# Attention probabilities turned by VectorE and DRAM in place of TensorE transposes

## The edit

The four groups of transposes of a step and their PSUM evacuation go. VectorE turns each 32x32 square of a tile's probabilities in place after GpSimd's division, four DMAs store the tile to a DRAM scratch, and one loads it turned into `pT`. ScalarE makes the high half from there and GpSimd the low half (VectorE did). A partition of `pT` then holds one of 4 heads x 32 keys rather than 2 heads x 64 keys; the value rows `v_bd` are loaded in that grouping, by eight DMAs rather than four, and VectorE's shift writes the probabilities in it. Tile 2's scores go to the PSUM banks that the transposes used, and tile 3's scores come earlier. The next x is loaded by chunk. The orders on all engines change, in the setup too; the last block keeps its TensorE transposes, in the new grouping. The core of it:

```diff
...
+    p_scr = nc.dram_tensor("p_scr", (TILES, P, HEADS * KEYS), F32, kind="Internal").ap()
...
+        pT = pT_s[:, :, :, :].rearrange("p l j n -> p l (j n)").rearrange("p l (t i j b) -> p l t i j b", t=TILES, j=PAIRS, b=SQUARE)
...
+            def store_probs(st, d, t):
+
+                sp.wait_ge(p_turned, st.at(d, PART * (t + 1)))
+                for i in range(P // SQUARE):
+                    rows_i = slice(i * SQUARE, (i + 1) * SQUARE)
+                    sp.dma_start(p_scr[t, :, :].rearrange("(g k) (i n) -> i k g n", k=SQUARE, i=P // SQUARE)[i],
+                                 s[rows_i, t % S_BUFS, :].rearrange("k (g n) -> k g n", g=GROUP)).then_inc(p_out[t], 16)
+
+            def load_probs_T(st, d, t):
+
+                sp.wait_ge(p_out[t], 64 * (st.number(d) + 1))
+                if d:
+                    sp.wait_ge(av, st.at(0, PER_BLOCK))
+                sp.dma_start(pT[:, LO, t, :, :, :].rearrange("p i j b -> p (i j b)").bitcast(F32), p_scr[t, :, :]).then_inc(p_in[t], 16)
...
+            def load_x_chunk(st, c):
+                if st.has_next2:
+                    sp.wait_ge(h_sum, st.at(1, PART * (c + 1)))
+                    sp.dma_start(xf[:, c, :], xT[c * P:(c + 1) * P, st.rows(2, 0, BLOCK)]).then_inc(x_in[c], 16)
...
+                store_probs(st, 0, 1)
+                load_x_chunk(st, 0)
+                load_probs_T(st, 0, 1)
+                load_x_chunk(st, 1)
+                store_probs(st, 0, 2)
                 if new_batch_1:
                     sp.wait_ge(scores, st.at(0, PER_BLOCK))
                     load_k(st.batch(1))
+                load_x_chunk(st, 2)
+                load_probs_T(st, 0, 2)
+                if st.has_prev:
+                    store(st, -1, 0)
+                load_x_chunk(st, 3)
+                store_probs(st, 0, 3)
                 if new_batch_2:
                     sp.wait_ge(l0_proj, st.at(1, PER_BLOCK))
                     load_cw(st.batch(2))
-                if st.has_next2:
-                    sp.wait_ge(h_sum, st.at(1, PER_BLOCK))
-                    load_x(st.rows(2, 0, BLOCK))
-                for pair in ((0, 1), (2, 3)):
-                    if st.has_prev:
-                        for t in pair:
-                            store(st, -1, t)
-                    for t in pair:
-                        load_residual(st, t)
+                load_probs_T(st, 0, 3)
+                load_residual(st, 0)
+                if st.has_prev:
+                    store(st, -1, 1)
+                load_residual(st, 1)
                 if new_batch_1:
                     sp.wait_ge(av, st.at(0, PER_BLOCK))
                     load_v(st.batch(1))
-
+                if st.has_prev:
+                    store(st, -1, 2)
+                    store(st, -1, 3)
+                load_residual(st, 2)
+                load_residual(st, 3)
+                if not st.last_but_one:
+                    store_probs(st, 1, 0)
+                    load_probs_T(st, 1, 0)
+
+            store_probs(Step(0), 0, 0)
+            load_probs_T(Step(0), 0, 0)
...
             def attn_scores(st, d, t):
+
                 if t == 0:
                     pe.wait_ge(q_lo, st.at(d, PER_BLOCK))
                     pe.wait_ge(k_in, 16 * GROUP * (st.batch(d) + 1))
+                elif t == 1:
+                    pe.wait_ge(softmax_step, st.at(d, SUB))
+                elif t == 2:
+                    pe.wait_ge(p0T_copied, st.at(1, PER_BLOCK))
                 else:
-                    pe.wait_ge(softmax_step, st.at(d, PART * (t - 1) + SUB))
-                score_products(st, d, t, sc_banks)
+                    pe.wait_ge(softmax_step, st.at(d, PART + SUB))
+                score_products(st, d, t, pT_banks if t == 2 else sc_banks)
...
-            def probs_T(st, t):
-                pe.wait_ge(p_norm, st.at(0, PART * (t + 1)))
-
-                if t >= 1:
-                    pe.wait_ge(pT_lo, st.at(0, PART * t))
-                for j in range(PAIRS):
-                    mm = pe.transpose(pT_ps[:, j * P:(j + 1) * P], s[:, t % S_BUFS, j * P:(j + 1) * P], ident[:, :])
-                mm.then_inc(pT_done, PART)
...
                 banks = att6_ps if st.last_but_one else att_ps
                 for a in range(2):
-                    mm = split_products(banks[c], lambda l, k: v_bd[:, l, c, a, :], lambda l, k: pT_s[:, l, 2 * c + a, :],
+                    mm = split_products(by_square(banks[c]), lambda l, k: v_bd[:, l, c, a, :],
+                                        lambda l, k: pT[:, l, :, :, 2 * c + a, :].rearrange("p t i b -> p (t i) b"),
...
                     layer0_proj(st, 1, 0)
                     attn_scores(st, 0, 2)
                     layer0_proj(st, 1, 1)
-                probs_T(st, 0)
+                attn_scores(st, 0, 3)
                 layer0_proj(st, 1, 2)
-                attn_scores(st, 0, 3)
-                probs_T(st, 1)
                 layer0_proj(st, 1, 3)
                 if st.has_prev:
                     pe.wait_ge(r_sum, st.at(-1, PER_BLOCK))
                 queries(st, 1, (0, 1), (0, 1))
-                probs_T(st, 2)
                 queries(st, 1, (0, 1), (2, 3))
                 queries(st, 1, (2,), ks)
-                probs_T(st, 3)
                 queries(st, 1, (3,), ks)
...
             def probs_T_hi(st, t):
-                if t == 0 and not st.has_prev:
-                    act.wait_ge(v_scr_out, 16 * BATCHES)
-                act.wait_ge(pT_done, st.at(0, PART * (t + 1)))
-                act.copy(pT_s[:, HI, :, t * P:(t + 1) * P], pT_ps[:, :].rearrange("p (j n) -> p j n", j=PAIRS)).then_inc(pT_hi, PART)
+                act.wait_ge(p_in[t], st.at(0, PER_BLOCK))
+                act.copy(pT[:, HI, t, :, :, :], pT[:, LO, t, :, :, :].bitcast(F32)).then_inc(pT_hi, PART)
...
                 probs_T_hi(st, 0)
                 probs_exp(st, 0, 2)
                 tanh(st, 1, 1)
+                h_split(st, 1, 1)
+                probs_exp(st, 0, 3)
                 tanh(st, 1, 2)
-                h_split(st, 1, 1)
+                h_split(st, 1, 2)
                 probs_T_hi(st, 1)
-                h_split(st, 1, 2)
-                probs_exp(st, 0, 3)
                 tanh(st, 1, 3)
                 h_split(st, 1, 3)
                 if prev:
                     normalise(st, -1, 0)
+                    normalise(st, -1, 1)
                 probs_T_hi(st, 2)
-                if prev:
-                    normalise(st, -1, 1)
                 q_split(st, 1, 0)
                 q_split(st, 1, 1)
...
+            def by_place(t):
+
+                return s[:, t % S_BUFS, :].rearrange("p (g c n) -> p c g n", g=GROUP, c=CHUNKS)
...
-            def probs_T_lo(st, t):
-                dve.wait_ge(pT_hi, st.at(0, PART * (t + 1)))
-                hi = pT_s[:, HI, :, t * P:(t + 1) * P].bitcast(F32)
-                dve.tensor_tensor(pT_s[:, LO, :, t * P:(t + 1) * P], pT_ps[:, :].rearrange("p (j n) -> p j n", j=PAIRS), hi,
-                                  ALU.subtract).then_inc(pT_lo, PART)
+                dve.tensor_reduce(den[:, t, :], by_head(s[:, t % S_BUFS, :]), AX_X, ALU.add).then_inc(sum_step, SUM)
+                dve.wait_ge(sum_step, st.at(d, PART * t + SUM))
+                dve.reciprocal(rden[:, t, :], den[:, t, :]).then_inc(sum_step, RECIP - SUM)
+
+            def turn_probs(st, d, t):
+                dve.wait_ge(p_norm, st.at(d, PART * (t + 1)))
+                squares = s[:, t % S_BUFS, :].rearrange("p (j n) -> p j n", n=SQUARE)
+                dve.transpose(squares, squares).then_inc(p_turned, PART)
...
                 sums(st, 0, 1)
-                if st.has_prev:
-                    h_add(st, 1, 0)
+                h_add(st, 1, 0)
+                turn_probs(st, 0, 1)
                 shifted(st, 0, 2)
-                if not st.has_prev:
-                    h_add(st, 1, 0)
-                probs_T_lo(st, 0)
                 h_add(st, 1, 1)
+                shifted(st, 0, 3)
                 sums(st, 0, 2)
                 h_add(st, 1, 2)
-                shifted(st, 0, 3)
-                probs_T_lo(st, 1)
+                turn_probs(st, 0, 2)
+                sums(st, 0, 3)
                 h_add(st, 1, 3)
                 h_split_last(st, 1)
-                sums(st, 0, 3)
-                probs_T_lo(st, 2)
+                turn_probs(st, 0, 3)
                 q_split(st, 1, 0)
                 q_split(st, 1, 1)
                 turn(st, 1, 0)
+                turn(st, 1, 1)
                 q_split(st, 1, 2)
-                probs_T_lo(st, 3)
-                turn(st, 1, 1)
                 q_split(st, 1, 3)
...
                 sums(st, 1, 0)
+                turn_probs(st, 1, 0)
                 shifted(st, 1, 1)
...
+            def probs_T_lo(st, t):
+                pool.wait_ge(pT_hi, st.at(0, PART * (t + 1)))
+                pool.tensor_tensor(pT[:, LO, t, :, :, :], pT[:, LO, t, :, :, :].bitcast(F32), pT[:, HI, t, :, :, :].bitcast(F32),
```

(96 more changed lines are left out.)

56 lines of the change are left out of this document (28 added, 28 removed).

## The computation

```python
# layer 0, x: (4, 1024, 512), ctx: (4, 64, 512)
p0 = softmax(x @ ctx.T)                       # one head, 64 keys
h = tanh(concat([x, p0 @ ctx]) @ trans_W + trans_b) + x
# layer 1, 16 heads of 32 features
Q, K, V = split_heads(h @ Wq.T + bq), split_heads(ctx @ Wk.T + bk), split_heads(ctx @ Wv.T + bv)
p = softmax(Q @ K.T / sqrt(32))               # (4, 16, 1024, 64)
y = h + merge_heads(p @ V) @ Wo.T + bo
out = (y - mean(y)) / sqrt(var(y) + 1e-5) * gamma + beta
```

## The kernel as it stood

| | before |
|---|---|
| time, median of 3 runs | 475.38 us (474.43 to 476.31) |
| the profiled execution's own time | 474.13 us |
| its span | 472.3 us |
| TensorE matmuls busy | 452.4 us (96%) |
| VectorE busy | 363.2 us (77%) |
| ScalarE busy | 239.4 us (51%) |
| GpSimd busy | 234.0 us (50%) |
| TensorE's share of the chain that ended last | 83% |
| the transposes of the probabilities in that chain | 4% (line 529) |

### Its profile

How to read it: one execution, slowest core, us unless ns; L and a number is a source line. 1 busy time by engine, 2 the same in 40 slices (tenths; PEclk the granted TensorE clock), 3 DMA queues, 4 the chain that set the end, 5 groups by cost and what they waited for, 6 DMA issues and landing times.

```text
span 472.3 us, 7291 instructions
## 1 busy us (share of the span) xinstructions
PE 452.4 (96%) x2340; PEld 376.6 (80%) x2340; DVE 363.2 (77%) x525; ACT 239.4 (51%) x385; POOL 234.0 (50%) x229
## 2 busy tenths in 40 slices
PE   8899979999999999999999999999999999999990
PEld 7788867788887888878887888878887888888780
DVE  4885688768886798668886798758886798788977
ACT  6674354751469125861369225761369224765531
POOL 1231046241558418671458517671557616653576
PEclk9999999999999999999999999999999999999997
DMA  8999045613023350526014360526014260056013
GB/s 257 339 298 237 7 108 115 223 21 70 3 65 136 101 123 0 158 89 157 0 33 167 93 130 0 155 68 177 1 34 168 76 125 2 22 168 168 1 44 134
DMA packets 58268, 50.44 MB, mean 107 GB/s; under 512 B 23680, under 2 KB 40832, under 8 KB 58240
## 3 DMA queue, kind: packets, MB, share of 16 engines
q1 hardware_dynamic: 58240, 50.09, 37.9%
HBM read 28.58 MB, written 20.97 MB: 105 GB/s over the span
## 4 chain that ended last, share of the span: by engine, by line
PE 83%; DVE 7%; issue 3%; ACT 3%; DMA 1%; SPq 1%; POOL 0%; DVEq 0%; ACTq 0%; POOLq 0%
PE acc L408 29%; PE out_ps L408 28%; PE sc_ps L408 13%; PE pT_ps L529 4%; PE pT_ps L443 3%; PE acc L485 1%; PE acc L486 1%; DVE pT_s L1046 1%; DMA xf<-xT 1%; ACT pT_s L780 1%; PE pT_ps L408 1%; DVE xf L1195 1%; PE pT_ps L454 1%; PE pT_ps L616 1%; DVE hf L981 1%
## 5 line engine op out<-in xcount | busy, mean ns | idle before, releaser
L1310 POOL TENSOR_TENSOR s<-s,rden 128x1024 f32<-128x1024 f32 x28 | 58.1, 2077 | 129.2 <-DVE rden L1041 129.2
L408 PE MATMUL acc<-x_s,w_s 128*128 128x512 f32 x384 | 96.9, 400 | 0.0
L408 PE MATMUL out_ps<-wo_s,act_s 128*128 128x512 f32 x360 | 91.3, 399 | 0.5 <-DVE act_s L975 0.4
L408 PEld LDWEIGHTS acc<-x_s,w_s 128*128 128x128 f32 x384 | 71.1, 190 | 15.5
L408 PEld LDWEIGHTS out_ps<-wo_s,act_s 128*128 128x128 f32 x360 | 65.6, 188 | 14.5 <-issue 0.6
L774 ACT ACTIVATE s<-s 128x1024 f32<-128x1024 f32 x28 | 29.7, 1062 | 77.2 <-DVE s L1030 77.2
L408 PEld LDWEIGHTS sc_ps<-k_bd,q_s 128*128 128x128 f32 x360 | 46.9, 190 | 5.8 <-DVE s L1030 3.0
L408 PE MATMUL sc_ps<-k_bd,q_s 128*128 128x256 f32 x360 | 48.2, 283 | 2.6 <-DVE s L1030 2.6
L408 PE MATMUL out_ps<-act_s,wq_s 128*128 128x512 f32 x192 | 48.2, 399 | 0.3 <-DVE act_s L985 0.3
L408 PE MATMUL acc<-act_s,wq_s 128*128 128x512 f32 x192 | 47.9, 399 | 0.0
L1333 POOL TENSOR_TENSOR r<-r,bcast 128x512 f32<-128x512 f32 x28 | 36.5, 1304 | 21.8 <-ACT r L796 20.8
(11 more groups left out here) (166 smaller groups left out, 742.6 us busy)
## 6 DMA issues: line engine op xcount, KB each, us to landing
h_scr<-h_turn SPq DMA_DIRECT2D x32, 256.0 KB, 4.4
r<-h_scr SPq DMA_DIRECT2D x28, 256.0 KB, 2.7
out<-r SPq DMA_DIRECT2D x28, 256.0 KB, 2.0
xf<-xT SPq DMA_DIRECT2D x6, 1024.0 KB, 5.6
xf<-xT SPq DMA_DIRECT2D x8, 256.0 KB, 5.1
cw_b<-cw_scr SPq DMA_DIRECT2D x6, 256.0 KB, 4.0
hf<-w SPq DMA_DIRECT2D x4, 256.0 KB, 4.5
h_turn<-wkT SPq DMA_DIRECT2D x4, 256.0 KB, 6.4
```

What stands on the lines that cost most here:

```text
L408: mm = pe.matmul(out_ap, stat(a, k), mov(b, k), start=first and k == ks[0] and j == 0, stop=last and k == ks[-1] and j == 2)
L1310: pool.tensor_tensor(p, p, rden[:, t, :].unsqueeze(2).to_broadcast((P, HEADS, KEYS)), ALU.mult).then_inc(p_norm, PART)
```

## Forecast, written ahead of the run

TensorE, busy 96% of the span, was taken as the bound; 72 us for six steady steps, some 5 for the first, less 2 for setup, added 75 to 475: 550 us, between 505 and 580.

## On the chip

Change in run time: +26.4%.

The kernel became slower: 600.41 us (median of 4 runs, 597.43 to 603.38) against 474.91, a ratio of 1.264 (95% interval 1.258 to 1.269), or 125.5 us. The profiled execution has a span of 601.6 us against 472.3. On the page, TensorE's busy share fell from 96% to 77%, and GpSimd's busy time rose from 234.0 to 295.0 us.

What follows compares the result with a forecast made beforehand.

Steps and rivals of the forecast that it cites:

- the sum: Whole kernel: 72 us for six steady steps, some 5 for the first step, less 2 for setup; 75 us slower.
- what lies behind the first step: Six steady steps: each loses about 12 us net, 72 us together.
- the first step with the setup ahead of it: Start of the kernel: first step loses some 5 us, reordered setup gives back 2.
- VectorE's delay: VectorE, in order, waits about 2 us for a division at three turns, delaying chunk 3: 3 us added.
- the path behind the division: Tile 3 to attention: turn 1.1, store 4.4, load some 4, copy 1.0, subtraction 2.6 us; ready near 318, attention previously 309.45.
- A stall of some 9 us: TensorE's queries: chunk 2's low half ready at about 306.5, wanted at 297.4; some 9 us.
- the 3.2 us a step of transposes: TensorE: four groups of transposes leave each step, at 0.79 us each; saves 3.2 us a step, 22 over seven.

Runs made afterwards that it cites:

- the run with both orders mended: Against the changed kernel: chunk 2's low half and tile 3's division ahead of the first affine on GpSimd, two VectorE turns behind the shifts following them; 564.32 us.

## Review

### Why the prediction was wrong

**The main cause.** Attention needs all four tiles of probabilities, and the last of them, tile 3, reached it 18 us later in a step than before: attention started 49.0 us after the step's start, where it had been 30.9. A step grew from 53.5 to 71.8 us. In the step read here, 8.0 of the 18.1 us are tile 3's division by its sums, which came later because VectorE and, behind it, ScalarE and GpSimd were held up in their orders; 10.1 are the longer path from the division to attention, through a DRAM scratch in place of TensorE's transposes. Taken away one after the other, the parts gave: two of VectorE's turns and two of GpSimd's operations moved, 600.41 to 564.32 us; no wait for the store and the load, 546.21; feature chunks 2 and 3 ahead of tile 3, 547.50; GpSimd's affines (the layer norm's scale and shift) moved behind, 524.77; the subtractions back on VectorE, 512.98. That is 87.4 of the 125.5 us. The trip through DRAM was worth 18.1 us while GpSimd's queue still held tile 3 up, and 63.4 with that mended (512.98 without a wait for it, 576.39 with it), though there it took 13.1 us from the turn's end to ScalarE's copy and in the changed kernel 9.4. So the causes overlap on one path, and a price holds only for the order in which it was taken.

**The direction held, the size did not.** 550 us was forecast, between 505 and 580, and 600.41 came. Slower was forecast for the right place: attention was said to wait for tile 3. The profiled execution grew by 129.3 us where the sum had 75: what lies behind the first step cost 109.7 in place of 72, and the first step with the setup ahead of it 19.6 in place of 3. Within a step the forecast came to 11.6 us, 3 for VectorE's delay and 8.6 for the path behind the division; 8.0 and 10.1 were measured.

**The term that was too small is VectorE's delay.** The forecast took GpSimd's affine and tile 3's division at the times of the kernel before and added 3 us for VectorE's waits, which delay feature chunk 3. The division came 8.0 us late. These lines are VectorE's, of the kernel before and then of the changed one (steps that began at 278.54 and 353.18):

```profile
...
298.26 0.69 DVE L981 TENSOR_TENSOR hf<-hf,xf 128x512 f32<-128x512 f32 x1 [0.70 <-ACT hf L749]
...
301.63 0.25 DVE L1041 RECIPROCAL rden<-den 128x16 f32<-128x16 f32 x1
...
```

```profile
...
354.02 1.25 DVE L1110 STREAM_TRANSPOSE s<-s 128x1024 f32<-128x1024 f32 x1 [2.15 <-POOL s L1378]
...
365.00 1.25 DVE L1110 STREAM_TRANSPOSE s<-s 128x1024 f32<-128x1024 f32 x1 [1.87 <-POOL s L1378]
...
380.89 0.25 DVE L1105 RECIPROCAL rden<-den 128x16 f32<-128x16 f32 x1
381.06 0.63 DVE L1036 TENSOR_TENSOR hf<-hf,xf 128x512 f32<-128x512 f32 x1
...
```

The way was the one forecast: VectorE made chunk 3's sum 27.9 us into the step (381.06), 8.2 later than before (298.26); ScalarE's normalise, the affine and the division stand behind it in turn and came as late. The waits for a division were about 2 us each, as forecast (2.15 and 1.87; the third turn did not wait). What failed is the step from these waits to 3 us of delay. Tile 3's own sums were done only 4.6 us later than before (381.14 against 301.88), so the division waited 4.7 us for the affine, 3.4 more than before. Moving two turns behind the shifts that follow them gave back 25.0 us (575.39), moving the division and chunk 2 ahead of the affine 9.7 (590.72), both together 36.1 (564.32).

**The path behind the division was sized nearly right.** 12.9 us were forecast from its end to attention, 14.4 were measured, and 4.3 had been enough with the transposes. The lines are of VectorE, SyncE's queue and ScalarE, in the order of time:

```profile
...
387.88 1.25 DVE L1110 STREAM_TRANSPOSE s<-s 128x1024 f32<-128x1024 f32 x1 [4.69 <-POOL s L1378]
...
389.15 1.78 SPq L363 DMA_DIRECT2D p_scr<-s  x4
...
392.95 0.34 SPq L371 DMA_DIRECT2D pT_s<-p_scr  x1
...
398.53 1.04 ACT L828 CAST pT_s<-pT_s 128x1024 fp32r<-128x1024 f32 x1
...
```

Store and load took 8.8 us, where 8.4 were forecast: the stores were issued at 389.15 as the turn ended, the load at 392.95, and this load landed in 5.0 (the median of all is 3.9). A load of some 4 us was an estimate that no row of the kernel before showed. Another 0.6 us passed before ScalarE, busy with a normalise, began the copy. The Trainium skill's page DMA: Bandwidth & Descriptors, in its section Anatomy of one DMA, gives a DMA a fixed part of about 2 us whatever its size, most of it the confirmation that the data has landed, and adds the time of the bytes; it is fitted to DMAs issued by GpSimd. These are issued by SyncE, and the stores of 128 KB, with a median of 2.4 us, agree with it. The loads of 512 KB, with a median of 3.9, lie above the 3.2 us that can be estimated from that fit of the Trainium skill's page.

**The queries' wait cost nothing of its own.** A stall of some 9 us was forecast for the low half of chunk 2, and 10.9 was measured. That the two are near is in part luck: the half was ready 7.9 us later in the step than forecast, and TensorE wanted it 6.1 later, as it had itself waited 4.47 us for a tanh, a wait that the forecast does not have. With chunk 2's half moved ahead alone, TensorE's wait for it fell from 69.7 to 14.4 us in all, and the time stayed (603.93): the wait for tile 3 rose from 14.3 to 58.2. Which wait ends last on the path counts; the largest one in the list may only cover it. By the same reasoning the 3.2 us a step of transposes that left TensorE were worth nothing: they lay ahead of attention, which now starts when tile 3 is ready.

**GpSimd's subtractions were priced by their length, not by the queue.** The last one was in the forecast, at 2.6 us, and took 2.35. In the changed kernel GpSimd stood idle 3.36 us ahead of it, so the subtractions ahead of it did not hold tile 3 up there. With the trip taken out they did: three subtractions, two divisions and two affines fill 16 us without a gap, which was not in the forecast. Moving the affines behind, with ScalarE's copy of tile 3 earlier, gave 22.7 us (547.50 to 524.77), and giving the subtractions to VectorE 11.8 more (512.98). They took 2.37 us on GpSimd and about 1.2 on VectorE, 1.98 times as long. The Trainium skill's GPSIMD Engine Reference, in Elementwise — side-by-side cycle accounting, has 1.96 as the ratio of the two engines for a float32 addition, and the trace agrees.

**The first step was missed by 15 us.** 5 us were forecast; the layer 0 scores behind the first attention came 19.6 us later (120.67 against 101.08). The timeline of the first step, several engines together:

```profile
...
69.39 5.16 SPq L282 DMA_DIRECT2D v_bd<-v_scr  x8
...
74.59 2.06 SPq L363 DMA_DIRECT2D p_scr<-s  x4
...
78.60 0.34 SPq L371 DMA_DIRECT2D pT_s<-p_scr  x1
...
82.56 1.04 ACT L828 CAST pT_s<-pT_s 128x1024 fp32r<-128x1024 f32 x1 [10.50 <-DMA pT_s<-p_scr]
...
84.47 0.67 ACT L799 ACTIVATE hf<-acc,bias 128x512 f32<-128x512 f32 x1
85.19 5.31 PE L461 MATMUL acc<-x_s,w_s 128*128 128x512 f32 x12 [11.63 <-ACT hf L799]
...
```

Tile 0's stores stand behind eight loads of value rows, and ScalarE, in order, waits 10.50 us for tile 0 with a tanh behind it that TensorE needs. No run altered this, so it is read from the trace and not tested; the wait for that tanh is 11.3 to 11.7 us in every variant measured here, and the scores come at 117 to 122 us. The setup, forecast to give back 2 us, gave nothing: the first of these scores on the same bank came at 52.3 us, and at 50.3 before.

**What stays open.** The fastest of these kernels, the one with the subtractions back on VectorE and no wait for the trip (512.98 us), is still 38 us above the kernel before; 20 of them lie in the first step (121.57 against 101.08), 13 in five steady steps. No kernel here had the real trip and a median under 564 us, so whether any order hides it wasn't found. What the added DMA traffic costs by itself was not tested either, as every variant kept it.

### What to carry to other kernels

A layout change that goes through DRAM is judged by the last tile that its consumer needs: add up turn, issue, store, load and split behind that tile, and compare the sum with the work that the bound engine has left there, not with what it saves. An operation that waits for another engine delays everything written behind it on its own engine, so waits may cost more than their sum: here two of 2 us, with the work that moved, put a tile 8 us later. Before a long wait is mended, see which wait stands right behind it: mending the longest one here moved it and gained nothing.

### What the hardware showed

TensorE slowed down after its longer waits. The windows below, of the changed kernel's steady step, have the busy time and count of each engine, then the granted clock (PEclk), then the DMA share and GB/s.

```profile
...
core 0: us, PE busy (x) PEld busy (x) DVE busy (x) ACT busy (x) POOL busy (x), PEclk, DMA share, GB/s
...
370.45:374.70 4.25, 4.25 (x12) 3.41 (x13) 4.11 (x4) 0.78 (x2) 2.28 (x2) 0.65 0.57 191
375.20:378.10 2.90, 2.90 (x13) 2.04 (x11) 2.45 (x3) 0.98 (x2) 1.90 (x1) 1.00 0.00 0
389.06:394.17 5.11, 5.11 (x13) 4.00 (x13) 0.08 (x2) 0.69 (x1) 4.97 (x4) 0.52 0.72 182
...
402.18:424.60 22.42, 22.42 (x112) 18.70 (x113) 14.96 (x25) 6.64 (x11) 11.15 (x9) 1.00 0.13 47
...
```

After the wait of 4.47 us twelve matmuls took 4.25 us at a granted clock of 0.65, and after that of 10.94 us 5.11 at 0.52, near the lower of its two levels (1.2 GHz); at a granted clock of 1.00 twelve take 2.80. The wait of 2.25 us ahead of attention was followed by a granted clock of 1.00. In a whole step of the kernel before it was 1.00 too. In the run with the subtractions back on VectorE, a wait of 2.48 us, with shorter ones ahead of it, was followed by twelve matmuls in 4.24 us at 0.65. This is why TensorE's busy time rose from 452.4 to 460.3 us although 224 transposes had left it: over the whole execution the queries of the first two chunks took 493 ns a matmul in place of 399, and the projections 433 in place of 400. In the changed kernel's steady step that time lay ahead of attention, which waited for tile 3 anyway. In the run with both orders mended it lies behind the wait for tile 3, on the path: attention's first twelve matmuls took 4.98 us at 0.52 after a wait of 6.3.
